# A windowed bit-by-bit floor in place of a two-sided correction, in a transformer layer's quantization

## The edit

The helper takes a window. It subtracts the window from the integer found, takes the difference to the input, peels powers of two from it (a compare that yields the power or 0, and a subtraction, for each), and from what is left forms the correction that is added to the input. `window` is 4 for the input of the gate and up projections and 8 for that of the down projection.

```diff
     def emit_floor(srcb, src_ap, dstb, dst_ap, c1b, c1_ap, gb, g_ap, width,
-                   extra_r=(), pool=False):
+                   extra_r=(), pool=False, window=8):
         ge = "gpsimd" if pool else "vector"
         OP("vector", [srcb] + list(extra_r), [intb],
            lambda e, s=src_ap, w=width: e.tensor_copy(int_t[:, 0:w], s), "flr")
         OP("vector", [intb], [c1b],
            lambda e, c=c1_ap, w=width: e.tensor_copy(c, int_t[:, 0:w]), "flr")
+        OP("vector", [c1b], [c1b],
+           lambda e, c=c1_ap, W=float(window): e.tensor_scalar(
+               c, c, -W, None, ALU.add), "flr")
         OP(ge, [srcb, c1b], [gb],
            lambda e, s=src_ap, c=c1_ap, g=g_ap: e.tensor_tensor(g, s, c, ALU.subtract), "flr")
-        OP("vector", [gb, c1b], [c1b],
+        lev = window
+        while lev >= 2:
+            OP("vector", [gb], [c1b],
+               lambda e, c=c1_ap, g=g_ap, L=float(lev): e.tensor_scalar(
+                   c, g, L, L, ALU.is_ge, ALU.mult), "flr")
+            OP("vector", [gb, c1b], [gb],
+               lambda e, c=c1_ap, g=g_ap: e.tensor_tensor(g, g, c, ALU.subtract), "flr")
+            lev //= 2
+        OP("vector", [gb], [c1b],
            lambda e, c=c1_ap, g=g_ap: e.scalar_tensor_tensor(
-               c, g, 1.0, c, ALU.is_ge, ALU.add), "flr")
-        OP("vector", [gb], [gb],
-           lambda e, g=g_ap: e.tensor_scalar(g, g, 0.0, -1.0, ALU.is_ge, ALU.add), "flr")
-        OP(ge, [c1b, gb], [dstb],
-           lambda e, c=c1_ap, g=g_ap, d=dst_ap: e.tensor_tensor(d, c, g, ALU.add), "flr")
+               c, g, 1.0, g, ALU.is_ge, ALU.subtract), "flr")
+        OP(ge, [srcb, c1b], [dstb],
+           lambda e, s=src_ap, c=c1_ap, d=dst_ap: e.tensor_tensor(d, s, c, ALU.add), "flr")
```

At the two calls:

```diff
                 emit_floor(t5f, bsl(t5f, 0, 1024), yq_c, bsl(yq_c, 0, 1024),
-                           c1ff, bsl(c1ff, 0, 1024), mbf, bsl(mbf, 0, 1024), 1024)
+                           c1ff, bsl(c1ff, 0, 1024), mbf, bsl(mbf, 0, 1024), 1024,
+                           window=4)
...
-                               c1ff, bsl(c1ff, 0, 1024), mbf, bsl(mbf, 0, 1024), 1024)
+                               c1ff, bsl(c1ff, 0, 1024), mbf, bsl(mbf, 0, 1024), 1024,
+                               window=8)
```

More of the change, by code:

```diff
@@ L302, in bap, with build @@
     return bass.AP(b.arena.t, p0 * w + b.off + col, [[w, pn]] + dims)
-def build(TPER=512, NTILE=4):
+def build(TPER=512, NTILE=4, dbg=False):
     L = TPER * NTILE
@@ L339, in build @@
     out = nc.dram_tensor("out", [2, L, D], F32, kind="ExternalOutput").ap()
+    if dbg:
+        d_xmid = nc.dram_tensor("d_xmid", [128, NTILE * TCH * 1024], F32).ap()
+        d_do = nc.dram_tensor("d_do", [128, NTILE * TCH * 1024], BF16).ap()
+        d_fs = nc.dram_tensor("d_fs", [128, NTILE * TCH * 1024], BF16).ap()
+        d_fl = nc.dram_tensor("d_fl", [128, NTILE * TCH * 1024], BF16).ap()
+        d_log = nc.dram_tensor("d_log", [16, NTILE * TT], BF16).ap()
+        d_y = nc.dram_tensor("d_y", [128, NTILE * TCH * 1024], BF16).ap()
+        d_yq = nc.dram_tensor("d_yq", [128, NTILE * TCH * 1024], BF16).ap()
+        d_z = nc.dram_tensor("d_z", [128, NTILE * TCH * 4096], BF16).ap()
+        d_zq = nc.dram_tensor("d_zq", [128, NTILE * TCH * 4096], BF16).ap()
     def dsc(name, shape):
@@ L1494, in emit_tile @@
                        ps_t[bank][:, 0:512], ALU.add), "wo")
+        if dbg:
+            DMA("sync", d_xmid[0:128, ti * TCH * 1024:(ti + 1) * TCH * 1024],
+                bsl(x_tok, 0, TCH * 1024), [x_tok], [dbuf(d_xmid)], "store")
+            DMA("sync", d_do[0:128, ti * TCH * 1024:(ti + 1) * TCH * 1024],
+                bsl(do_tok, 0, TCH * 1024), [do_tok], [dbuf(d_do)], "store")
+            DMA("sync", d_fs[0:128, ti * TCH * 1024:(ti + 1) * TCH * 1024],
+                bsl(fs_tok, 0, TCH * 1024), [fs_tok], [dbuf(d_fs)], "store")
+            DMA("sync", d_fl[0:128, ti * TCH * 1024:(ti + 1) * TCH * 1024],
+                bsl(fl_tok, 0, TCH * 1024), [fl_tok], [dbuf(d_fl)], "store")
+            DMA("sync", d_log[0:16, ti * TT:(ti + 1) * TT],
+                bsl(logf, 0, TT, 0, 16), [logf], [dbuf(d_log)], "store")
         BA.free(wob); BA.free(otok); BA.free(orms); BA.free(ofeatc)
@@ L1538, in emit_ffn_group @@
                                                     bsl(ffsc, 3, 4), ALU.mult), "aq")
+                if dbg:
+                    DMA("sync", d_y[0:128, (ti * TCH + tc) * 1024:(ti * TCH + tc + 1) * 1024],
+                        bsl(yq_c, 0, 1024), [yq_c], [dbuf(d_y)], "store")
                 OP("scalar", [yq_c, ffst], [t5f],
@@ L1543, in emit_ffn_group @@
                 emit_floor(t5f, bsl(t5f, 0, 1024), yq_c, bsl(yq_c, 0, 1024),
-                           c1ff, bsl(c1ff, 0, 1024), mbf, bsl(mbf, 0, 1024), 1024)
+                           c1ff, bsl(c1ff, 0, 1024), mbf, bsl(mbf, 0, 1024), 1024,
+                           window=4)
+                if dbg:
+                    DMA("sync", d_yq[0:128, (ti * TCH + tc) * 1024:(ti * TCH + tc + 1) * 1024],
+                        bsl(yq_c, 0, 1024), [yq_c], [dbuf(d_yq)], "store")
                 DMA("sync", bap(yqf, (tc - g0) * 128, [[GK * 128, 8], [1, 128]]),
@@ L1591, in emit_ffn_group @@
                            bsl(tslc, ti2 * 512, (ti2 + 1) * 512), ALU.mult, ALU.mult), "ffu")
+            if dbg:
+                for ti2, tc in enumerate(tcs):
+                    DMA("sync", d_z[0:128, (ti * TCH + tc) * 4096:(ti * TCH + tc + 1) * 4096],
+                        bsl(z_tok, ti2 * 4096, (ti2 + 1) * 4096), [z_tok], [dbuf(d_z)],
+                        "store")
             BA.free(wgus[0]); BA.free(wgus[1]); BA.free(tslc); BA.free(yqf)
@@ L1626, in emit_zq @@
                                bsl(z_tok, ti2 * 4096 + c0, ti2 * 4096 + c0 + 1024),
-                               c1ff, bsl(c1ff, 0, 1024), mbf, bsl(mbf, 0, 1024), 1024)
+                               c1ff, bsl(c1ff, 0, 1024), mbf, bsl(mbf, 0, 1024), 1024,
+                               window=8)
+                if dbg:
+                    DMA("sync", d_zq[0:128, (ti * TCH + tc) * 4096:(ti * TCH + tc + 1) * 4096],
+                        bsl(z_tok, ti2 * 4096, (ti2 + 1) * 4096), [z_tok], [dbuf(d_zq)],
+                        "store")
                 DMA("sync", bap(zqf, ti2 * 128, [[GK * 128, 32], [1, 128]]),
@@ L1682, in build @@
         emit_tile(ti)
-    OP("sync", [dram_bufs["out"]], [], lambda e: e.nop(), "fence")
+    fence_reads = [dram_bufs["out"]]
+    if dbg:
+        fence_reads += [dbuf(t) for t in (d_xmid, d_do, d_fs, d_fl, d_log,
+                                          d_y, d_yq, d_z, d_zq)]
+    OP("sync", fence_reads, [], lambda e: e.nop(), "fence")
     P.finalize()
```

## What the kernel has to compute

```python
def _act_quant(x):
    scale = 127.0 / jnp.clip(jnp.max(jnp.abs(x), axis=-1, keepdims=True), 1e-05)
    xq = jnp.clip(jnp.round(x * scale), -128.0, 127.0) / scale
    return x + jax.lax.stop_gradient(xq - x)

def _bitlinear(x, w):
    return jnp.einsum('bsi,oi->bso', _act_quant(x), _weight_quant(w))

gate = jax.nn.silu(_bitlinear(x, w_gate))       # 1024 -> 4096
up = _bitlinear(x, w_up)                        # 1024 -> 4096
return _bitlinear(gate * up, w_down)            # 4096 -> 1024
```

## Baseline

| | before |
|---|---|
| time, median of 2 runs | 10983.87 us (10941.82 to 11025.93) |
| profiled execution | 10968.36 us, span of its slowest core 10966.6 us |
| cores 0 to 3, cores 4 to 7, median span | 10913.4 us, 10966.2 us |
| PE busy | 4794.3 us (44%) |
| DVE (VectorE) busy | 4239.5 us (39%), 8780 instructions |
| ACT (ScalarE) busy | 1260.0 us (11%) |
| chain that ended last, by engine | PE 35%, DMA 24%, DVE 24%, issue 5%, DVEq 5%, ACT 5% |
| mean granted clock of TensorE | 0.662 on the slowest core |

### Its profile

One profiled execution on the slowest core, in us unless ns is written; L12 is line 12 of the kernel. 1 busy time (PEld: TensorE's weight loads), 2 busy tenths in 40 slices (PEclk: granted clock), 3 DMA queues, 4 the chain that ended last, 5 costly groups with the idle time before them and its releaser, 6 DMA issues.

```text
span 10966.6 us, 71958 instructions; the slowest of 8 cores (10899.8 to 10966.6 us)
## 1 busy us (share of the span) xinstructions
PE 4794.3 (44%) x19727; PEld 1889.1 (17%) x19727; DVE 4239.5 (39%) x8780; ACT 1260.0 (11%) x1596; POOL 11.8 (0%) x18
## 2 busy tenths in 40 slices
PE   0050465442534654634352654715353654815343
PEld 0020232120101332211110331302020231301010
DVE  0043663234241674143222476053332486043232
ACT  2234000110100000110100100111010100111010
POOL 0000000000000000000000000000000000000000
PEclk9965577775655667766565657957575756957575
DMA  8779202221312002212222101312222100312222
GB/s 207 196 153 197 45 6 52 47 68 49 91 46 87 24 1 43 59 48 63 72 70 84 31 1 25 69 33 76 65 74 89 39 1 16 66 42 69 73 67 74
DMA packets 1266737, 718.29 MB, mean 65 GB/s; under 512 B 938662, under 2 KB 1200808, under 8 KB 1266344
## 3 DMA queue, kind: packets, MB, share of 16 engines
q1 hardware_dynamic: 1250632, 671.69, 24.0%
q0 software_dynamic: 11488, 25.24, 1.5%
q10 hardware_dynamic: 4224, 16.78, 0.4%
HBM read 537.45 MB, written 67.11 MB: 55 GB/s over the span
## 4 chain that ended last, share of the span: by engine, by line
PE 35%; DMA 24%; DVE 24%; issue 5%; DVEq 5%; ACT 5%; SPq 3%; ACTq 0%; POOLq 0%
DMA ba<-s_wdT 10%; DMA ba<-ba 5%; DVEq L1693 5%; DVE ba L1057 3%; SPq L383 2%; PE psC L1345 2%; PE psD L1345 2%; PE psB L1345 2%; PE psA L1345 2%; DVE ba L454 2%; PE psA L1285 2%; DVE ba L1453 2%; DVE fa L447 2%; DVE fa L449 2%; ACT fa L1620 1%
## 5 line engine op out<-in xcount | busy, mean ns | idle before, releaser
L1644 PE MATMUL psA<-ba 128*128 128x512 bf16 x512 | 302.4, 591 | 1620.2 <-DMA ba<-ba 1273.7
L1345 PE MATMUL psC<-ba 128*128 128x512 bf16 x1024 | 240.2, 395 | 571.0 <-DMA ba<-ba 541.5
L1644 PE MATMUL psC<-ba 128*128 128x512 bf16 x512 | 302.6, 591 | 388.9 <-DMA ba<-s_wdT 385.5
L1400 DVE CAST fa<-psT 128x16 f32<-128x16 bf16 x32 | 5.6, 176 | 1127.7 <-PE psT L1396 1125.1
L1644 PEld LDWEIGHTS psA<-ba 128*128 128x128 bf16 x512 | 54.5, 106 | 2028.9 <-issue 2028.9
L1057 DVE SCALAR_TENSOR_TENSOR ba<-ba,fa 128x512 bf16<-128x512 bf16 x512 | 381.7, 751 | 42.7 <-issue 0.9
L1620 ACT ACTIVATE fa<-ba,fa 128x1024 f32<-128x1024 bf16 x128 | 158.9, 1242 | 1917.6 <-DVE fa L1615 1301.0
L1656 DVE SCALAR_TENSOR_TENSOR fa<-psA,fa 128x512 f32<-128x512 f32 x16 | 12.0, 752 | 937.4 <-PE psB L1648 937.4
L1562 PE MATMUL psA<-ba 128*128 128x512 bf16 x512 | 139.0, 421 | 535.5 <-DMA ba<-ba 534.6
L1656 DVE SCALAR_TENSOR_TENSOR fa<-psC,fa 128x512 f32<-128x512 f32 x16 | 12.0, 752 | 860.1 <-PE psD L1648 860.1
L1096 PE MATMUL psE<-ba 128*4 128x512 bf16 x64 | 22.6, 516 | 704.2 <-DMA ba<-ba 704.2
(11 more groups left out here) (283 smaller groups left out, 9462.6 us busy)
## 6 DMA issues: line engine op xcount, KB each, us to landing
ba<-s_wdT SPq DMA_DIRECT2D x1024, 128.0 KB, 2.1
ba<-s_w SPq DMA_DIRECT2D x64, 1024.0 KB, 6.8
ba<-s_wgT SPq DMA_DIRECT2D x64, 1024.0 KB, 5.2
ba<-s_wuT SPq DMA_DIRECT2D x64, 1024.0 KB, 5.6
fa<-w_gate SPq DMA_DIRECT2D x64, 512.0 KB, 5.0
fa<-w_up SPq DMA_DIRECT2D x64, 512.0 KB, 4.9
fa<-w_down SPq DMA_DIRECT2D x64, 512.0 KB, 5.2
fa<-x ACTq DMA_DIRECT2D x8, 2048.0 KB, 8.0
```

Source lines behind the costliest of these rows:

```text
L1345: r = e.matmul(ps_t[bank][:, 0:TGW], bsl(w1m, k * 128, (k + 1) * 128), gate_ap(k, tg), start=(k == 0), stop=(k == 31))
L1644: e.matmul(ps_t[bklo][:, 0:512], bsl(zqf, k * GK * 128 + tlo * 128, k * GK * 128 + (tlo + 1) * 128), bsl(wdb, 0, 512), start=(k == 0), sto ...
```

## On the chip

The kernel now needs 8.4% more time.

| | before | after |
|---|---|---|
| time, median | 10942.33 us (10921.91 to 11025.93, 10 runs) | 11873.94 us (11853.21 to 11950.74, 11 runs) |
| ratio | | 1.0843, 95% interval 1.0809 to 1.0876 |
| span of the profiled execution's slowest core | 10966.6 us | 11894.7 us |
| VectorE busy, instructions | 4239.5 us, 8780 | 5100.6 us, 9676 |
| ScalarE busy | 1260.0 us | 1260.2 us |

What follows compares the result with a forecast made beforehand. The prediction took VectorE alone to set the pace where the change acts. Pairs of 803 and 134 us sum to 937 us, less about 10 us; 10984 + 927 = 11911 us, range 11840 to 11980 us.

Steps and rivals of the forecast that it cites:

- The floor is on the path at every call: In the floor helper's 160 calls, VectorE alone sets the pace; 7.65 us from one ScalarE scaling to the next.
- The counter-case: Floor calls lie under later-ending transfers or matmuls, so added work fills idle time: 10984 us; chance of within 2% 0.02.
- One tensor_scalar goes and one comes: In the floor helper, the dropped -1 correction and the added window's offset cancel.
- A pair costs 0.77 + 1.32 = 2.09 us: On VectorE's chain, an added tensor_scalar takes 0.77 us and a tensor_tensor 1.32 us, together 2.09 us.
- 803 us ahead of the down projection: Floor calls on the down projection's input: 128 calls x 3 pairs x 2.09 us add 803 us.
- 134 us ahead of the gate and up projections, less 10 us for statistics that slip between: There, 32 calls x 2 pairs x 2.09 us add 134 us; the next chunk's small statistics may save about 10.
- TensorE's longer idle time costs nothing: TensorE idles longer before each down projection, but its matmuls there wait for weights, so nothing was counted.
- The absolute time: Whole kernel: 10984 us before plus 927 us added gives 11911 us.

## Afterwards

### Why the prediction was right

The kernel took 11873.94 us, 931.6 us more than before (ratio 1.0843, interval 1.0809 to 1.0876). The main cause is that the new floor sends 896 more fp32 operations of 128x1024 through VectorE at a place where the next step waits for each of them: each pair of a compare and a subtraction takes 2.07 us there, 384 pairs ahead of the down projection and 64 ahead of the gate and up projections. With the pairs left out and the rest of the new helper kept, the kernel took 10986.6 us against 10943.42 us (1.0017, interval 0.9972 to 1.0061), so the pairs are the whole of it, as closely as that interval tells. Direction, mechanism and sum of the forecast held; one small deduction in it was wrong, as said below.

- *The floor is on the path at every call.* Right. From one ScalarE scaling to the next a piece of 1024 columns took 7.65 us before and 13.86 us after, and the added operations stand in the chain one behind the other. The counter-case is shown too: 384 such pairs, put beside the down projection's matmuls with the old helper in place, left the kernel at 10979.24 us (1.0017), while VectorE's idle time ahead of that projection's add fell from 1797.5 to 999.7 us.
- *One tensor_scalar goes and one comes.* Right: 111.4 us for the old correction, 110.8 us for the new offset, and no measurable difference in the kernel without the pairs.
- *A pair costs 0.77 + 1.32 = 2.09 us.* Nearly: it is 2.07 us, since a subtraction is followed after 1.30 us as a rule. 1.32 us was read from one place where the gap was longer. Over 384 pairs this is 8 us.
- *803 us ahead of the down projection.* 7 us too much, by the price of the pair: ScalarE's wait for the piece ahead grew by 6.22 us over 96 pieces, and 128 x 6.22 = 796 us. With the pairs there alone the kernel took 799.3 us more by the medians (interval of the ratio 1.0718 to 1.0832).
- *134 us ahead of the gate and up projections, less 10 us for statistics that slip between.* The 134 us were right and the deduction of 10 us was wrong. From the first scaling ahead of those projections to the first one ahead of the down projection the eight groups took 133.6 us more (1421.1 to 1554.7 us, medians of the cores), and from chunk to chunk it was 4.18 us more on average, which is two whole pairs. The next chunk's statistics stood between the floor's operations before the change already, and the longer floor hid no more of them. The deduction and the 7 us too much above partly cancel, so that the sum, 927 us where these rows give 930, is nearer than its parts: that much is luck.
- *TensorE's longer idle time costs nothing.* Right within what can be seen. The mean granted clock of the slowest core fell from 0.662 to 0.654 (medians of cores 4 to 7: 0.663, 0.653), as more of the span is spent where TensorE does nothing and the clock is low: 928 us more at 0.50 alone would give about 0.65. In the stretch of pieces of the last tile (us, PE, PEld, DVE, ACT, POOL busy, granted clock, DMA share, GB/s):

```profile
11690.00:11740.00 50.00, 0.00 (x0) 0.00 (x0) 41.07 (x44) 4.97 (x4) 0.00 (x0) 0.50 0.09 21
```

It is idle there at a granted clock of 0.50, the level of 1.2 GHz, and stands at 0.50 in the down projection behind it too, in the kernel after (11765 to 11880 us) as in the one before (10845 to 10952 us). VectorE's wait for the down projection's matmuls was 1797.5 us before and 1814.5 us after. Outside the feed-forward blocks the span is 1.5 us longer on the slowest cores and 6.0 us by the medians of the eight, so no slower matmul in attention is hidden in the sum.
- *The absolute time.* 11911 us was forecast and 11873.94 us measured. The added 927 us were 5 us short; the rest is the time before, which the first two runs gave as 10983.87 us and ten runs as 10942.33 us.

The two prices differ because the operations do. A compare with a constant has one tensor operand and took 696 ns, a subtraction of two tensors took 1227 ns over as many elements. This is what the Trainium skill says under "VectorE: DVE Perf Modes", section "The perf-mode tier table (the rule you actually need)": on fp32 in SBUF `tensor_scalar` runs two elements a cycle and `tensor_tensor` one. The trace agrees once the part that doesn't go with the length is taken off. The durations at 1024 elements are as 1.76 to 1 (1227 / 696), and the kernel before has both operations on a single element too:

```profile
L1536 DVE TENSOR_TENSOR fa<-fa 128x1 f32<-128x1 f32 x32 | 5.1, 159 | 2.7 <-issue 0.4
L1528 DVE TENSOR_SCALAR fa<-fa 128x1 f32<-128x1 f32 x32 | 4.9, 154 | 2.4
```

With its 1225 ns and 696 ns at 1024 elements, the other 1023 elements take 1066 ns in the one and 542 ns in the other, as 1.97 to 1. A single element alone takes 0.16 us and 0.15 us.

### What to carry to other kernels

Price an added operation by where it stands before pricing its length: read from the chain whether the stage alternates between two engines with nothing under it. There each operation costs its duration and the gap behind it times its count, and the start-to-start time of neighbours in the chain gives both in one number; take it from several places, not one. Work that doesn't feed that chain can fit in a wait that is there anyway: here 738.5 us of VectorE's work fitted under the down projection at no measurable cost, though VectorE was the engine that set the pace in the stage just before it.

A mean clock that falls after a change isn't a cause by itself. Look at the stretches: here the added time itself was spent at the low level with TensorE idle, and the wait for the down projection's matmuls grew by 17 us in all (1797.5 to 1814.5 us).

### What the runs showed of the hardware

Operations of VectorE that depend on each other, with a drain between them, start 0.07 to 0.09 us after the end of the one before (0.69 us of work in a 0.77 us step, 1.23 us in a step of 1.30 us, at some places 1.32 us). Over the 896 added instructions the idle time before them is 71.7 us, 0.080 us each, so 8% of what the change cost is not computing but the gaps of a chain of short dependent operations.
